# Layer 2 of a recommendation tower in fp32r, with weights and inputs in high and low parts

### Which function is being tuned?

```python
e = stack([tbl_t[ids[:, t]] for t in range(26)], axis=1)          # 2048 x 26 x 128
combined = concatenate([dense[:, None, :], e], axis=1)            # 2048 x 27 x 128
inter = einsum('bfd,bgd->bfg', combined, combined)
z = concatenate([dense, inter[:, iu0, iu1], dense], axis=1)       # upper triangle: 351 pairs
h = maximum(z @ W_top1 + b_top1, 0.0)                             # 607 x 512
h = maximum(h @ W_top2 + b_top2, 0.0)                             # 512 x 256
y = h @ W_top3                                                    # 256 x 1
```

### What does the change do?

Layer 2's weights are split once at the start into a high part (ScalarE copies to fp32r) and a low part (VectorE subtracts). ScalarE writes each chunk of layer 1's output in float32 into one of two buffers and then copies it to an fp32r high part; VectorE subtracts the two for the low part. TensorE does three fp32r products in place of one fp32 product. The software DMA's descriptor ring goes from 8192 to 4096 bytes, and the result's row moves into unused partitions of the tile that holds the Gram matrices. In the last turn's network, TensorE no longer waits for all four chunks before layer 2 begins.

```diff
-        h1 = sbuf("h1", [P, CHUNKS1, SPAN])
+        h1_high = sbuf("h1_high", [P, CHUNKS1, SPAN], f32r)
+        h1_low = sbuf("h1_low", [P, CHUNKS1, SPAN], f32r)
+        h1 = sbuf("h1", [P, 2, SPAN])
...
-        y = sbuf("y", [1, SPAN])
+        y = gsb[3 * ROWS:3 * ROWS + 1, 0:2, :].rearrange("o v s -> o (v s)")
...
             def layer2(m, c, chunks):
 
-                pe.wait_ge(mlp_moved, m * STEPS + max(chunks[-1] + 1, CHUNKS1 - 1 + c))
+                pe.wait_ge(mlp_moved, m * STEPS + CHUNKS1 - 1 + c)
+                pe.wait_ge(w2_low_ready, 1)
+                w = slice(c * P, (c + 1) * P)
+                o = psM[c % 2][:, 0:SPAN]
                 for k in chunks:
-                    last = pe.matmul(psM[c % 2][:, 0:SPAN], w2s[:, k, c * P:(c + 1) * P], h1[:, k, :],
-                                     start=k == 0, stop=k == CHUNKS1 - 1)
+                    if c == 0:
+                        pe.wait_ge(h1_high_ready, m * CHUNKS1 + k + 1)
+                    pe.matmul(o, w2_high[:, k, w], h1_high[:, k, :], start=k == 0, stop=False)
+                    pe.matmul(o, w2_low[:, k, w], h1_high[:, k, :], start=False, stop=False)
+                    if c == 0:
+                        pe.wait_ge(h1_low_ready, m * CHUNKS1 + k + 1)
+                    last = pe.matmul(o, w2_high[:, k, w], h1_low[:, k, :], start=False, stop=k == CHUNKS1 - 1)
...
-            pe.wait_ge(mlp_moved, last_turn * STEPS + CHUNKS1)
             for c in range(CHUNKS2):
                 layer2(last_turn, c, range(CHUNKS1))
...
+            def low_h1(m, c):
+                dve.wait_ge(h1_high_ready, m * CHUNKS1 + c + 1)
+                dve.tensor_tensor(h1_low[:, c, :], h1[:, c % 2, :], h1_high[:, c, :].bitcast(fp32),
+                                  ALU.subtract).then_inc(h1_low_ready, 1)
...
+            dve.wait_ge(w2_high_ready, 1)
+            dve.tensor_tensor(w2_low[:, :, :], raw_w2[:, :, :], w2_high[:, :, :].bitcast(fp32), ALU.subtract)\
+               .then_inc(w2_low_ready, 1)
...
+                low_h1(turn - 1, 0)
                 gram(turn, 0)
-                for k in V_PACKS[1]:
+                low_h1(turn - 1, 1)
+                low_h1(turn - 1, 2)
+                pack(turn, 1, V_PACKS[1][0])
+                low_h1(turn - 1, 3)
+                for k in V_PACKS[1][1:]:
                     pack(turn, 1, k)
                 gram(turn, 1)
...
             def relu1(m, c):
                 act.wait_ge(mlp_ready, m * STEPS + c + 1)
-                act.activation(h1[:, c, :], psM[c % 2][:, 0:SPAN], ACT.Relu, bias=b1s[:, c:c + 1])\
+
+                if c >= 2:
+                    act.wait_ge(h1_low_ready, m * CHUNKS1 + c - 1)
+                else:
+                    act.wait_ge(h1_low_ready, m * CHUNKS1)
+                act.activation(h1[:, c % 2, :], psM[c % 2][:, 0:SPAN], ACT.Relu, bias=b1s[:, c:c + 1])\
                    .then_inc(mlp_moved, 1)
+                act.wait_ge(mlp_moved, m * STEPS + c + 1)
+                act.activation(h1_high[:, c, :], h1[:, c % 2, :], ACT.Copy).then_inc(h1_high_ready, 1)
...
+            act.activation(w2_high[:, :, :], raw_w2[:, :, :], ACT.Copy).then_inc(w2_high_ready, 1)
             act.wait_ge(item_low, ITEMS)
...
-    nc = bacc.Bacc("TRN2", target_bir_lowering=False, num_devices=1, dynamic_dma_scratch_size=8192)
+    nc = bacc.Bacc("TRN2", target_bir_lowering=False, num_devices=1, dynamic_dma_scratch_size=4096)
```

More of the change, by code:

```diff
@@ L87, in build @@
         terms = sbuf("terms", [P, 2, TERMS, P])
-        y = sbuf("y", [1, SPAN])
-        w2s = sbuf("w2s", [P, CHUNKS1, HIDDEN2])
+        w2_high = sbuf("w2_high", [P, CHUNKS1, HIDDEN2], f32r)
+        with ExitStack() as early:
+            raw_w2 = sbuf("raw_w2", [P, CHUNKS1, HIDDEN2], stack=early)
+        w2_low = sbuf("w2_low", [P, CHUNKS1, HIDDEN2], f32r)
         w3s = sbuf("w3s", [P, CHUNKS2])
@@ L130, in build @@
         low_ready = sem("low_ready")
+        w2_high_ready = sem("w2_high_ready")
+        w2_low_ready = sem("w2_low_ready")
+        h1_high_ready = sem("h1_high_ready")
+        h1_low_ready = sem("h1_low_ready")
         mlp_ready = sem("mlp_ready")
@@ L216, in _ @@
             load_dense(0)
-            sp.dma_start(w2s[:, :, :], w2.rearrange("(k p) n -> p k n", p=P)).then_inc(constants_in, 16)
+            sp.dma_start(raw_w2[:, :, :], w2.rearrange("(k p) n -> p k n", p=P)).then_inc(constants_in, 16)
             sp.dma_start(w3s[:, :], w3).then_inc(constants_in, 16)
@@ L516, in _ @@
             low_terms(TURNS - 1, 1)
+            for c in range(CHUNKS1):
+                low_h1(TURNS - 1, c)
         @block.scalar
@@ L589, in store_y @@
                 act.wait_ge(y_stored, m * 16 + 16)
-                act.activation(y[:, :], psM[0][0:1, 0:SPAN], ACT.Copy).then_inc(mlp_moved, 1)
+                act.activation(y, psM[0][0:1, 0:SPAN], ACT.Copy).then_inc(mlp_moved, 1)
                 act.wait_ge(mlp_moved, m * STEPS + STEPS)
-                act.dma_start(out[:, bass.ds(m * SPAN, SPAN)], y[:, :]).then_inc(y_stored, 16)
+                act.dma_start(out[:, bass.ds(m * SPAN, SPAN)], y).then_inc(y_stored, 16)
             act.sem_inc(y_stored, 16)
```

### What did one profiled run look like?

One profiled execution on the slowest core, in us unless ns is written; L12 is line 12 of the kernel. 1 busy time (PEld: TensorE's weight loads), 2 busy tenths in 40 slices (PEclk: granted clock), 3 DMA queues, 4 the chain that ended last, 5 costly groups with the idle time before them and its releaser, 6 DMA issues.

```text
span 377.4 us, 10081 instructions
## 1 busy us (share of the span) xinstructions
PE 339.9 (90%) x4128; PEld 323.7 (86%) x4128; DVE 253.2 (67%) x192; ACT 186.0 (49%) x335; POOL 253.0 (67%) x263
## 2 busy tenths in 40 slices
PE   0649758799999999999999999999999999999767
PEld 0649758699989998999999998999899999999565
DVE  3979793896739793896469773969389746933210
ACT  2546523456534744375445654474447543555322
POOL 2878877777777777777777777777777777760000
PEclk9988996899999999999999999999999999999969
DMA  7973263235143423334233523443333423220000
GB/s 243 399 227 99 81 206 100 79 82 151 54 104 96 125 77 102 83 80 138 68 96 95 146 55 100 101 119 78 99 86 82 135 68 97 65 63 13 13 17 0
DMA packets 22815, 38.89 MB, mean 103 GB/s; under 512 B 6920, under 2 KB 11664, under 8 KB 22800
## 3 DMA queue, kind: packets, MB, share of 16 engines
q1 hardware_dynamic: 14316, 21.24, 19.0%
q0 software_dynamic: 8192, 16.79, 16.8%
q10 hardware_dynamic: 292, 0.67, 0.5%
HBM read 35.52 MB, written 0.01 MB: 94 GB/s over the span
## 4 chain that ended last, share of the span: by engine, by line
PE 81%; DVE 7%; DMA 5%; issue 3%; SPq 2%; ACT 1%; ACTq 0%; DVEq 0%
PE psT L296 18%; PE psT L297 18%; PE psT L333 8%; PE psG L333 7%; PE psM L362 7%; PE psM L350 5%; PE psM L351 4%; DMA ids<-lookup_ids 4%; PE psM L355 4%; PE psT L312 4%; DVE onehot L446 4%; PE psG L312 3%; PE psM L370 2%; DVE table_low L471 2%; SPq L177 1%
## 5 line engine op out<-in xcount | busy, mean ns | idle before, releaser
L275 POOL DMA_INDIRECT rows<-tbl,idx x256 | 252.2, 985 | 84.3 <-issue 76.2
L446 DVE TENSOR_TENSOR onehot<-psI,row_number 128x2048 fp32r<-128x2048 f32 x80 | 178.6, 2282 | 38.6 <-ACT psI L529 25.4
L296 PE MATMUL psT<-onehot,table_high 128*128 128x256 f32 x640 | 162.1, 293 | 22.9 <-DVE table_low L471 14.0
L297 PE MATMUL psT<-onehot,table_low 128*128 128x256 f32 x640 | 159.2, 288 | 0.0
L296 PEld LDWEIGHTS psT<-onehot,table_high 128*128 128x128 f32 x640 | 126.3, 197 | 26.9 <-issue 18.8
L297 PEld LDWEIGHTS psT<-onehot,table_low 128*128 128x128 f32 x640 | 126.5, 198 | 0.0
L547 ACT ACTIVATE vecT<-psT 128x256 f32<-128x256 f32 x80 | 51.2, 643 | 69.7 <-PE psT L297 68.7
L427 DVE COPY gsb<-psT 27x432 f32<-27x432 f32 x32 | 19.4, 606 | 37.3 <-PE psT L333 36.8
L350 PE MATMUL psM<-terms_high,w_high 128*128 128x256 f32 x128 | 34.0, 296 | 6.5 <-ACT terms_high L574 6.5
L333 PEld LDWEIGHTS psT<-vecT 128*64 128x64 f32 x1024 | 32.6, 143 | 5.7 <-issue 3.4
L333 PE MATMUL psT<-vecT 128*64 128x54 f32 x1024 | 34.6, 228 | 1.9 <-DVE vecT L453 1.0
(11 more groups left out here) (33 smaller groups left out, 249.5 us busy)
## 6 DMA issues: line engine op xcount, KB each, us to landing
ids<-lookup_ids SPq DMA_DIRECT2D x40, 256.0 KB
rows<-tbl,idx POOLq DMA_INDIRECT x256
stage<-tbl SPq DMA_DIRECT2D x7, 512.0 KB, 12.7
stage<-w_terms SPq DMA_DIRECT2D x5, 256.0 KB, 2.7
gsb<-tbl SPq DMA_DIRECT2D x2, 512.0 KB, 8.2
terms<-dense_t SPq DMA_DIRECT2D x8, 128.0 KB, 2.5
terms<-gsb SPq DMA_DIRECT2D x15, 39.0 KB
terms<-gsb SPq DMA_DIRECT2D x15, 36.0 KB
```

Source lines behind the costliest of these rows:

```text
L275: pool.indirect_dma_start(out=rows[b][:, s, :], out_offset=None, in_=table, in_offset=bass.IndirectOffsetOnAxis(ap=idx[:, 2 * turn + b, s: ...
L296: pe.matmul(o, table_high[u][:, k, :], hot, start=k == 0, stop=False)
L297: last = pe.matmul(o, table_low[u][:, k, :], hot, start=False, stop=k == BLOCKS - 1)
L446: dve.tensor_tensor(onehot[u % HOTS][:, :, :], psI[n][:, u % 2, :].unsqueeze(1).to_broadcast([P, BLOCKS, SPAN]), row_number[:, :].unsqueez ...
```

### How fast was the old version?

| quantity | before |
|---|---|
| time, median of 3 runs | 379.16 us (379.05 to 380.14) |
| the profiled execution's own time | 379.17 us |
| its span | 377.4 us |
| TensorE (PE) busy | 339.9 us, 90% |
| VectorE (DVE) busy | 253.2 us, 67% |
| ScalarE (ACT) busy | 186.0 us, 49% |
| GpSimd (POOL) busy | 253.0 us, 67%, last indirect DMA issued at 337.0 us |
| chain that ended last | PE 81%, DVE 7%, DMA 5% |
| layer 2's matmuls, L362 | 128 records, 30.2 us, mean 380 ns |
| layer 1's matmuls with the low inputs, L355 | 128 records, 20.9 us, mean 287 ns |

### What happened to the run time?

The edit hardly moved the run time (+0.49%).

| quantity | before | after |
|---|---|---|
| time, median of 15 runs | 379.05 us (377.35 to 380.29) | 380.85 us (379.81 to 382.5) |
| ratio after / before | | 1.0049, 95% interval 1.0032 to 1.0065 |
| the profiled execution's own time | 379.17 us | 379.94 us |
| its span | 377.4 us | 378.1 us |

The change makes the kernel slower by about 0.5%, which is 1.8 us by the medians and 1.9 by the ratio (0.0049 x 379.05). The profiled execution of the changed kernel is one of its quicker ones (0.9 us under its median), so its trace shows only 0.7 us more span.

What follows compares the result with a forecast made beforehand. TensorE was taken to bound the turns, holding 81% of the chain. The terms +1.8 - 0.3 + 0.5 - 1.2 sum to +0.8 us, for a forecast of 379.9 us, 8 times in 10 between 377.3 and 382.6.

Steps and rivals of the forecast that it cites:

- no difference beyond 0.3%: Whole kernel: time stays within 0.3% of the kernel before, chance 0.42.
- the slower side: Whole kernel: slower than the kernel before by over 0.3%, chance 0.33.
- The gain per turn: Layer 2 on TensorE in a turn: 24 fp32r matmuls take 2.9 us against 3.5 for 16 fp32 records, gaining 0.6.
- The wait that eats it: Loop turns: ScalarE's pack follows VectorE's low part 1 and chunk 3; transposes start 0.8 us later, 0.5 won back.
- The net per turn: Six turns of the loop: each loses 0.3 us, +1.8 us together.
- Over the loop: Turns of the loop: six losing turns cost +1.8 us, the last turn gives -0.3.
- the forecast of a gain of 0.3 us: Last turn in the loop: no one-hots ahead of the low parts, so it gains 0.3 us.
- The start: Start: splitting layer 2's weights holds VectorE some 1.7 us, of which 0.5 falls on TensorE's path.
- The last network: Last network: chunks 0 to 2 of layer 2 run ahead, leaving about 2.5 us of 3.7 after chunk 3: -1.2.
- the smaller ring or VectorE's subtractions: Gathers: either slows them past their some 7 us to spare, time over 383 us; no separate chance given.
- ScalarE and VectorE might be in time: Loop: both in time every turn, whole 0.6 us stays in 7 turns, about 374.5 us; no separate chance given.

### Why was the prediction right, and where its steps were off?

The forecast was 379.9 us, with no difference beyond 0.3% as the likeliest case; measured were 380.85 us and a ratio of 1.0049, inside the stated range, on the slower side that had a chance of 0.33.

**The main cause.** The faster products of layer 2 are worth 4.2 us in the seven turns of the loop, and splitting the inputs of layer 2 costs 4.9 us there. With the three fp32r products and no split of the inputs the kernel took 375.61 us; with the split and the old fp32 products it took 384.41 us; before it was 379.05 to 379.37. In the loop 4.4 of the 4.9 us arise in one place. TensorE transposes gathered rows in packs of four tables, ScalarE moves pack 0 of the second half out of a PSUM bank, and TensorE needs that bank for the next packs. In ScalarE's program chunk 3, the last of the four chunks of layer 1's output, and its high copy stand in front of this move, and chunk 3 waits until VectorE has made the low part of chunk 1. With that one move put ahead of chunk 3, and nothing else, the changed kernel took 375.65 us in place of 380.85.

**The gain per turn** was forecast as 0.6 us, from 0.22 us between fp32 records and 0.12 us between fp32r matmuls. It is 0.59 to 0.60 in every turn with the products alone. The Trainium skill, page "TensorE: Matmul & The Clock Gate", section "Wait — 56ns, not 53.3ns?", gives columns ÷ 2.4 GHz + 2.5 ns, which is an estimate of 109 ns for 256 columns; the traces have 120 ns at granted clock 1.00 (2.4 GHz) with a weight load for each matmul, so the measurement decides. For 1.2 GHz its columns ÷ 1.2 GHz gives an estimate of 213 ns, and the traces agree (0.21 us at granted clock 0.50).

**The wait that eats it** was forecast by its mechanism: VectorE's late low part 1, then chunk 3, its copy and pack 0 on ScalarE, then the transposes of packs 2 and 3, 0.8 us late in each of six turns, of which layer 2's remaining products win back 0.5. The mechanism holds; both sizes were too large. Packs 2 and 3 start 0.68, 0.59, 0.91, 0.35, 0.31 and 0.53 us later against packs 0 and 1 than before, 0.56 in the mean, and what follows up to the Gram matrices wins back 0.39 (3.17 us in place of 3.56). The wait came out smaller for two reasons: instructions of one engine overlap by 0.07 to 0.1 us where they don't depend on one another (in turn 4 VectorE's low parts begin at 223.96, while its copies before them end at 224.03), and VectorE is not equally late in each turn. The net per turn was forecast as +0.3 us and is +0.18 in the mean of the six. Over the loop that is +0.8 us, where the forecast had +1.5.

**Why the wait differs by turn.** VectorE makes three one-hots (for the next turn's lookups) ahead of the low part of chunk 0, and those wait for ids that come by DMA and that ScalarE moves. The changed kernel's timeline in turn 3:

```profile
172.87 0.60 ACT L562 ACTIVATE psI<-ids 128x512 f32<-128x512 int32 x1 [0.68 <-DMA ids<-lookup_ids]
...
173.60 6.69 DVE L464 TENSOR_TENSOR onehot<-psI,row_number 128x2048 fp32r<-128x2048 f32 x3 [3.18 <-ACT psI L562]
...
174.14 2.08 PE L344 MATMUL psT<-vecT 128*64 128x54 f32 x64
...
183.49 0.48 ACT L616 ACTIVATE h<-psM,b1s 128x256 f32<-128x256 f32 x1 [1.30 <-DVE h_low L500]
...
185.08 1.09 PE L323 MATMUL psT<-ident,rows 128*128 128x128 f32 x8 [0.91 <-ACT vecT L593]
```

and in turn 5:

```profile
254.66 0.60 ACT L562 ACTIVATE psI<-ids 128x512 f32<-128x512 int32 x1 [0.27 <-DMA ids<-lookup_ids]
...
255.39 6.69 DVE L464 TENSOR_TENSOR onehot<-psI,row_number 128x2048 fp32r<-128x2048 f32 x3 [2.49 <-ACT psI L562]
...
256.55 2.08 PE L344 MATMUL psT<-vecT 128*64 128x54 f32 x64
...
265.28 0.47 ACT L616 ACTIVATE h<-psM,b1s 128x256 f32<-128x256 f32 x1 [0.69 <-DVE h_low L500]
...
266.88 1.09 PE L323 MATMUL psT<-ident,rows 128*128 128x128 f32 x8 [0.31 <-ACT vecT L593]
```

Against the Gram matrices of the first half (L344), ScalarE's move of the ids starts 1.27 us ahead in turn 3 and 1.89 in turn 5, and the one-hots end 6.15 us later in turn 3 (180.29 against 174.14) and 5.53 in turn 5 (262.08 against 256.55): VectorE is 0.62 us later, and TensorE's wait is 0.60 us longer. In the last turn, which has no one-hots for a next one, the forecast of a gain of 0.3 us held (-0.31).

**The start** was put at +0.5 us for splitting layer 2's weights, and the traces show 0.57. In the changed kernel VectorE's subtraction for these weights stands ahead of the one-hots of turn 1 (first two lines; the third is the start of the first network):

```profile
70.11 1.23 DVE L521 TENSOR_TENSOR w_low<-raw_w,w_high 128x1024 fp32r<-128x1024 f32 x1 [0.25 <-ACT w_high L668]
...
71.37 6.69 DVE L464 TENSOR_TENSOR onehot<-psI,row_number 128x2048 fp32r<-128x2048 f32 x3
...
90.12 0.28 PE L361 MATMUL psM<-terms_high,w_high 128*128 128x256 f32 x1
```

and the start of the first network in the kernel before:

```profile
89.90 0.28 PE L350 MATMUL psM<-terms_high,w_high 128*128 128x256 f32 x1
```

From the start of VectorE's last subtraction for layer 1's weights to the first network it is 20.38 us in the kernel before (69.52 to 89.90) and again 20.38 with ring and result's row moved alone; it is 20.95 in the changed kernel (69.17 to 90.12) and in the three other kernels that split layer 2's weights. The one-hots start 1.47 us later, where the forecast held VectorE for 1.7. What comes ahead of this point varies from execution to execution: the changed kernel's trace is 0.35 us ahead there, so only 0.22 us is left at the first network.

**The last network** was put at -1.2 us, since layer 2 need not wait for chunk 3. From the last products with the low inputs of layer 1 to layer 3 it takes 3.85 us (371.10 to 374.95) in place of 4.92 (369.25 to 374.17), and 3.85 again with the pack moved: -1.07. In the profiled execution most of this gain was lost again, because the granted clock there stood at 0.50, that is 1.2 GHz, for longer. Granted clock (PEclk, the third figure from the right) of the changed kernel in two stretches behind TensorE's idle time of 6.5 us ahead of the last network:

```profile
366.00:368.00 2.00, 2.00 (x11) 2.00 (x11) 0.43 (x1) 0.89 (x2) 0.00 (x0) 0.50 0.00 0
368.00:370.00 2.00, 2.00 (x15) 2.00 (x14) 0.33 (x1) 0.89 (x2) 0.00 (x0) 0.75 0.00 0
```

and of the kernel before:

```profile
366.00:368.00 2.00, 2.00 (x18) 2.00 (x18) 0.00 (x0) 0.47 (x1) 0.00 (x0) 0.98 0.00 0
368.00:370.00 2.00, 1.89 (x16) 1.69 (x15) 0.00 (x0) 0.54 (x2) 0.00 (x0) 1.00 0.00 0
```

Layer 1 of the last network up to its last low products took 7.91 us (363.19 to 371.10) in place of 7.07 (362.18 to 369.25), +0.84; with the pack moved it took 6.77 (360.21 to 366.98). The Trainium skill, the same page, section "What's actually happening", says that the window of the clock's monitor runs freely and doesn't reset when a kernel starts, and that therefore the moment of the rise varies, by 0.5 us to either side. The traces agree that it varies: behind the same idle time of 6.5 us the low stretch of this network lasted about 3.8 us before, 5.8 in the changed kernel and 3.2 with the pack moved. That is more than the page's variation, and no run here shows the reason.

**The rivals.** The forecast saw a risk that the smaller ring or VectorE's subtractions would slow the gathers. Neither did: with the ring at 4096 bytes and the result's row moved alone the kernel took 379.16 us, ratio 1.0, and in the changed kernel a gather takes 988 ns in the mean, 985 before. That ScalarE and VectorE might be in time and leave the whole gain was forecast as 374.5 us; the kernel without the split of layer 2's inputs took 375.61 and the one with the pack moved 375.65, so the change could have come within about 1 us of this, but for one instruction's place.

**What stays open.** The total was met in part by luck. The terms that the traces show sum to +0.3 us (+0.57 at the start, +0.8 in the loop, -1.1 at the end), where the forecast's terms sum to +0.8 and the medians differ by 1.8. In the profiled executions the clock adds 0.84 us and the earlier arrival at the split of the weights takes 0.35 off, which gives their 0.8 us; about 1 us of the median's 1.8 is not in them. The waits and the clock's rise vary from execution to execution, and only one execution of the changed kernel has a trace; whether its loop loses more in the usual execution wasn't measured. The same holds for the gain from moving the pack: of the 4.1 us between the two profiled executions 3.4 lie in the loop and 1.1 in the clock of the last network's layer 1, less 0.4 at the start; the medians are 5.2 apart.

### What carries over to other kernels?

When a chain of small extra steps is given to an engine that has time to spare, look in its program order for the next release that the critical engine waits for, and put that release ahead of the new steps. A mean busy share of 49% said that ScalarE had room; the time lost came from one move of 0.7 us behind 0.9 us of less urgent work. Measure the two halves of such a trade apart (the faster product without its preparation, the preparation without the product): here they were -4.2 and +4.9 us around layer 2 in the seven turns, and their sum met the whole within 0.1 us.

### What did the runs show that was not expected?

The idle time that the page of the profile counts ahead of the transposes (3.4 us) is less than what the wait costs. Moving ScalarE's pack ahead took 4.4 us out of the seven stretches around layer 2: packs 2 and 3 then start not 1.73 us after packs 0 and 1, as before the change, but 1.58, since the faster first part of layer 2 stands between them. The page counts less because it lets a matmul of layer 2 last 0.28 us, and idle time begins at that end (225.37 + 0.28 = 225.65 to 226.00 in turn 4), while without the wait the transposes start 0.12 us after it (224.20 to 224.32 with the pack moved).

The start of the kernel took 1.6 us less in one trace than in another, by the first lookups of turn 1: 69.66 us with ring and result's row moved alone, 71.23 in the kernel before. The medians of these two kernels are the same, and 1.4 us of it is one wait of TensorE for ScalarE (4.0 in place of 5.4 us). It makes most of the 1.9 us between these two executions (377.29 and 379.17); the runs of one kernel spread over 3 us.
